# Gamma and beta of the token layernorm: from two GpSimd passes to VectorE scalar-tensor-tensor passes

### What does this kernel compute?

```python
x = jnp.einsum('bnp,pd->bnd', patches, W) + b
mu = jnp.mean(x, axis=-1, keepdims=True)
var = jnp.mean(jnp.square(x - mu), axis=-1, keepdims=True)
x_hat = (x - mu) * jax.lax.rsqrt(var + 1e-05)
h = x_hat * gamma + beta                      # the token layernorm
h = h + attn(_layernorm(h), w_qkv, w_proj, b_proj)
h = h + experts(_layernorm(h), W_router, b_router, experts_inter, experts_out)
```

### What does the change do?

`affine` is gone from GpSimd's list of steps. `front_b` now makes, for each of the three tiles, `(x - mean) * gamma` in one scalar-tensor-tensor pass and `(that) * rstd + beta` in a second, six passes on VectorE in place of the three normalising ones, with one wait on VectorE's own semaphore between the two sets. Two semaphores between VectorE and GpSimd go with it.

```diff
-                def affine(n, beta_too):
-
-                    if beta_too:
-                        b = bet[:T].rearrange("p (a d) -> p a d", a=1).broadcast_to([T, TILES, D])
-                        pool.wait_ge(h0_scaled, n + 1)
-                        pool.tensor_tensor(h0[:T], h0[:T], b, ALU.add).then_inc(h0_made, 1)
-                        return
-                    pool.wait_ge(xhat_made, n + 1)
-                    need(pool, h0_next_moved, 16 * n)
-                    g = gam[:T].rearrange("p (a d) -> p a d", a=1).broadcast_to([T, TILES, D])
-                    pool.tensor_tensor(h0[:T], xn[:T], g, ALU.mult).then_inc(h0_scaled, 1)
-
...
-                    (-8.5, lambda n, parity: affine(n, False)),
-                    (-7.5, lambda n, parity: affine(n, True)),
...
-                FRONT = 10
+                FRONT = 11
...
                     newton(ve, ra, rb, rc, rstd, step)
-                    normalise(xn, xn, mv, rstd).then_inc(xhat_made, 1)
+                    for k in range(TILES):
+                        last = dve.scalar_tensor_tensor(out=xn[:T, k, :], in0=xn[:T, k, :], scalar=mv[:T, k, 0:1],
+                                                        in1=gam[:T], op0=ALU.subtract, op1=ALU.mult)
+                    step(last)
+                    need(dve, h0_next_moved, 16 * n)
+                    for k in range(TILES):
+                        last = dve.scalar_tensor_tensor(out=h0[:T, k, :], in0=xn[:T, k, :], scalar=rstd[:T, k:k + 1],
+                                                        in1=bet[:T], op0=ALU.mult, op1=ALU.add)
+                    last.then_inc(h0_made, 1)
```

More of the change, by code:

```diff
@@ L249, in audio_tower @@
             ln_guess = sem("ln_guess")
-            xhat_made = sem("xhat_made")
             h0_made = sem("h0_made")
@@ L309, in audio_tower @@
             raw_made = sem("raw_made")
-            h0_scaled = sem("h0_scaled")
             h0_next_moved = sem("h0_next_moved")
@@ L881, in front_b @@
                     newton(ve, ra, rb, rc, rstd, step)
-                    normalise(xn, xn, mv, rstd).then_inc(xhat_made, 1)
+                    for k in range(TILES):
[7 more added lines that the diff above has]
+                    last.then_inc(h0_made, 1)
                 def front_c(n):
-                    step, _ = chain(front_own, FRONT, n, 5)
+                    step, _ = chain(front_own, FRONT, n, 6)
                     dve.wait_ge(h0_made, n + 1)
@@ L890, in front_d @@
                 def front_d(n):
-                    step, c = chain(front_own, FRONT, n, 7)
+                    step, c = chain(front_own, FRONT, n, 8)
                     dve.wait_ge(ln_guess, n * 4 + 4)
```

### What does the profiler show before the change?

How to read it: one execution, slowest core, us unless ns; L and a number is a source line. 1 busy time by engine, 2 the same in 40 slices (tenths; PEclk the granted TensorE clock), 3 DMA queues, 4 the chain that set the end, 5 groups by cost and what they waited for, 6 DMA issues and landing times. The chain is left out here.

```text
span 1535.0 us, 24170 instructions
## 1 busy us (share of the span) xinstructions
PE 1237.4 (81%) x8256; PEld 1063.6 (69%) x8256; DVE 889.8 (58%) x2137; ACT 688.1 (45%) x1250; POOL 658.9 (43%) x564
## 2 busy tenths in 40 slices
PE   2378889788788877978798797986416999999997
PEld 2367668577576756757577585774315999999997
DVE  4554766767648676774867667674423444544442
ACT  0156555655546554564655555574302333333230
POOL 4331332543526434351643525442354545554533
PEclk9679789798887987878898897996657999999999
DMA  5111222222322222222222221211312323343422
GB/s 127 48 50 33 59 75 45 61 57 57 73 43 52 61 53 59 44 67 50 49 57 56 73 50 40 52 33 30 89 21 75 81 33 89 93 96 93 103 28 26
DMA packets 77618, 91.48 MB, mean 60 GB/s; under 512 B 27065, under 2 KB 65888, under 8 KB 77368
## 3 DMA queue, kind: packets, MB, share of 16 engines
q1 hardware_dynamic: 60120, 77.53, 19.4%
q0 software_dynamic: 17408, 12.85, 6.6%
HBM read 36.93 MB, written 20.01 MB: 37 GB/s over the span
## 5 line engine op out<-in xcount | busy, mean ns | idle before, releaser
L574 POOL TENSOR_SCALAR_AFFINE_SELECT probs_all<-probs_all 128x512 f32<-128x512 f32 (+1 forms) x192 | 131.8, 687 | 533.0 <-ACT probs_all L707 532.1
L1082 PE MATMUL score<-big,kh 128*128 128x372 f32 (+1 forms) x640 | 225.5, 440 | 114.0 <-DVE probs_all L930 99.5
L1082 PEld LDWEIGHTS score<-big,kh 128*128 128x128 f32 x640 | 128.6, 232 | 167.8 <-DVE probs_all L930 128.1
L930 DVE SCALAR_TENSOR_TENSOR probs_all<-score,probs_all 128x744 f32<-128x744 f32 (+1 forms) x192 | 158.6, 826 | 84.0 <-ACT probs_all L703 57.4
L699 ACT ACTIVATE probs_all<-score 128x744 f32<-128x744 f32 (+1 forms) x192 | 135.3, 705 | 113.5 <-PE score L1082 112.5
L1387 POOL DMA_INDIRECT out<-y,lists x64 | 116.0, 1813 | 141.6 <-DVE y L1480 131.0
L1082 PE MATMUL work<-mel_wa,xa 120*124 120x256 f32 (+1 forms) x384 | 150.6, 392 | 29.9 <-DMA xb<-xa 29.9
L920 DVE TENSOR_SCALAR probs_all<-probs_all 128x744 f32<-128x744 f32 (+1 forms) x192 | 149.8, 780 | 27.5 <-ACT probs_all L699 27.4
L703 ACT ACTIVATE probs_all<-probs_all 128x744 f32<-128x744 f32 (+1 forms) x192 | 142.0, 739 | 48.8 <-DVE probs_all L920 44.9
L589 POOL DMA_INDIRECT table<-entry,place_i x96 | 127.1, 1324 | 59.1 <-issue 33.8
L1082 PE MATMUL work<-mel_wb,xb 120*124 120x256 f32 (+1 forms) x384 | 150.9, 393 | 0.0
(11 more groups left out here) (176 smaller groups left out, 3053.3 us busy)
## 6 DMA issues: line engine op xcount, KB each, us to landing
big<-q_hl SPq DMA_DIRECT2D x256, 46.5 KB, 2.2
probs_all<-in_w_in SPq DMA_DIRECT2D x8, 1024.0 KB
xraw<-in_w_out SPq DMA_DIRECT2D x8, 1024.0 KB
h_next<-h SPq DMA_DIRECT2D x16, 372.0 KB
h_kept<-h_next SPq DMA_DIRECT2D x16, 372.0 KB
out<-h SPq DMA_DIRECT2D x16, 372.0 KB
tokens<-xn SPq DMA_DIRECT2D x16, 372.0 KB
xa<-xa SPq DMA_DIRECT2D x16, 310.6 KB
```

The source lines that it names most:

```text
L574: pool.affine_select(out=a, in_=a, compare_op=ALU.is_ge, fill=0.0, base=0, pattern=pattern, channel_multiplier=-1).then_inc(causal_done, 1)
L930: dve.scalar_tensor_tensor(out=a, in0=x_, scalar=SCALE, in1=a, op0=ALU.mult, op1=ALU.max).then_inc(max_done, 1)
L1082: last = pe.matmul(o, lhs, rhs, start=(t == 0), stop=(t == len(terms) - 1))
```

### How long did it take before?

| what | value |
|---|---|
| time, median of 3 | 1539.11 us (1536.45 to 1540.25) |
| span of the profiled execution | 1535.0 us |
| TensorE busy | 1237.4 us (81%) |
| VectorE busy | 889.8 us (58%) |
| ScalarE busy | 688.1 us (45%) |
| GpSimd busy | 658.9 us (43%) |

### What was expected?

No engine is full; TensorE stops where a chain over ScalarE, VectorE and GpSimd is late. 8 x 1.8 gained less 8 x 1.25 lost gives 4.4 us, plus 1 or 2 us in the first pair: 1534 us, range 1515 to 1556.

### Did it help?

About level: a run takes 0.49% more time than it did.

The change makes the kernel slower: 1546.78 us (median of 8 runs, 1539.84 to 1549.53) against 1539.01 us (median of 8, 1536.16 to 1541.88). The ratio is 1.0049, with a 95% interval of 1.0032 to 1.0066, so 5 to 10 us are lost. The forecast was 5 us faster.

A forecast was written before the change was run, and what follows sets the result against it.

The forecast's parts named there:

- The price of the added passes: VectorE's six passes ahead of the softplus pass: about 1.25 us more a pair, 20 us if unhidden in all 16.
- What GpSimd's passes cost: TensorE's stops for top-two step and mask: removing both GpSimd passes returns about 1.8 and 1.27 us in half the pairs.
- the held clamp: VectorE's clamp pass, stretched to 5.00 us by GpSimd: without the beta pass the top-two stop shrinks by about 1.8 us.
- the mask: TensorE's stop for GpSimd's causal mask: no longer queued behind the gamma pass, it may give back 1.27 us.
- The other side: Stops for GpSimd stay, VectorE's 1.25 us falls on TensorE every pair: about 1559 us; chance of over 0.3% slower 0.35.
- The first pair: The first pair's layernorm, with nothing to hide it, was to add 1 or 2 us of gain.

### Why was the prediction wrong?

**The main cause.** The three passes that VectorE gained run just ahead of the softplus pass that TensorE waits for in each pair; in the pair looked at that stop went from 1.70 to 3.06 us. Moving the three beta passes behind the softplus pass, with all work kept, took the kernel from 1546.8 to 1519.0 us, level with the 1519.3 us of the kernel that has neither GpSimd's passes nor any in their place. So the price of the place is about 28 us. TensorE paid it in two ways. In the profiled executions it stood idle 16.6 us longer than in the kernel without such passes (278.1 to 294.7 us), and was busy 13.9 us longer with the same 8256 matmuls (1237.0 to 1250.9 us), with about 30 us more at 1.2 GHz (415 to 445 us).

**The price of the added passes: the step that failed.** The prediction said 1.25 us a pair, 20 us in all, as delay of TensorE, and put nothing down for TensorE's own speed. The delay was about right. VectorE's work ahead of the softplus pass grew by 1.38 us, from passes of 0.479 us that run three in 1.28 us, where 0.426 us each had been assumed. The stop, summed over the 15 pairs that have it, was 44.3 us after the change against 26.7 us in the kernel without such passes and 22.2 us before: 17.6 us of delay. What was missing is the clock: a stop was priced at its length, and the matmuls that run at the lower clock because of it were left out. Their part was 13.9 us. So the price was 27.5 us (1546.8 less 1519.3) and not 20. That the stop bears on the clock was seen with the passes left in place: ten unneeded products put into it took the time at 1.2 GHz to about 353 us and the kernel to 1522.0 us. The split is rough. Over all executions of the two kernels (8 and 4) the mean clock was 0.859 and 0.863, which is 20 us more at 1.2 GHz, and about 9 us by estimate at the rate of the profiled pair (13.9 us for 30). The Trainium skill ("TensorE: Matmul & The Clock Gate", section "HAM oscillation — how this bites in real kernels") describes matmuls that wait for a DMA's operands, fall to the lower clock and start again at it, and prices that at half of the time at that clock. Half of the 30 us between the two profiled executions is 15 us, an estimate by that page; with 13.9 us the trace agrees.

**What GpSimd's passes cost: right in kind, too large in size.** The prediction gave back 1.8 us for the held clamp and 1.27 us for the mask in half of the pairs, and 1 or 2 us in the first, about 26 us. Taken out alone, the two passes gave 20 us (1539.2 to 1519.3 us), nearly all of it idle time of TensorE (19.5 us in the profiled executions). The holds went as said: in the kernel after, the longest clamp fell from 5.06 to 1.37 us, the waits for the top-two step from 25.0 to 13.1 us, those for the mask from 16.6 to 8.6 us. But the prediction took 8 of the 16 pairs to have the long clamp; in the trace of the kernel before five clamps are held for about 5 us, and three more for 2.1 to 3.7 us. The Trainium skill ("SBUF — State Buffer", section "Who interferes with whom") says that a VectorE instruction that takes the SBUF port pair shared with GpSimd waits for the whole GpSimd instruction if that came first. The clamp of 5.00 us, which starts at 536.30 us in the kernel before, agrees: a mask pass was running on GpSimd then. It stayed held beyond that one instruction, over the three behind it, of which the last is a split of 2.34 us from 538.70 us:

```profile
535.74 0.63 POOL L574 TENSOR_SCALAR_AFFINE_SELECT probs_all<-probs_all 58x464 f32<-58x464 f32 x1
536.33 1.82 POOL L556 TENSOR_TENSOR h<-h,bet 124x768 f32<-124x768 f32 x1
538.10 0.63 POOL L574 TENSOR_SCALAR_AFFINE_SELECT probs_all<-probs_all 128x512 f32<-128x512 f32 x1
```

**The sum.** 26 us back less 20 us paid gave a gain, set at 5 us; 20 us back less 27.5 us paid is a loss of 7.5 us, and 7.8 us was measured. Both measured terms are differences to the kernel without such passes, so they add up by construction.

**The two terms are not independent.** With the three passes added and both GpSimd passes kept, the kernel took 1548.6 us, 9.4 us more than before and not 27.5: the delay alone carries the clamp past most of GpSimd's beta pass, and no clamp takes over 2.33 us. So taking GpSimd's passes out of that kernel was worth nothing clear of the noise (1.8 us). The same alignment works the other way: five products put into the short stop of the kernel before made it slower by 0.5%, as nine clamps instead of five were then held for 4.5 us or more.

**The other side.** The prediction's way to a slower kernel, 1559 us, was that the stops for GpSimd stay and VectorE's 1.25 us falls whole on TensorE in every pair. The second half came true, in 15 of the 16 pairs. The stops for GpSimd did shrink, and the kernel was slower all the same.

**The first pair.** It was to gain 1 or 2 us, as nothing hides its layernorm. Nothing came of it: the normalising for attention starts at 59.72 us after the change, at 59.67 us before. The timeline of the kernel after shows why:

```profile
50.23 5.42 DVE L867 SCALAR_TENSOR_TENSOR xn<-xn,mv,gam 124x256 f32<-124x256 f32 x3
50.61 4.76 POOL L546 TENSOR_TENSOR xb<-xraw,xa 80x994 fp32r<-80x994 f32 x2 [5.88 <-ACT xa L621]
...
59.72 1.06 DVE L849 TENSOR_SCALAR xn<-h,mv,rstd 124x256 f32<-124x256 f32 x3
```

GpSimd, free of gamma and beta, began its split of the next input at 50.61 us instead of 54.66 us, and held the three gamma passes for 5.42 us instead of 1.28.

**What stays open.** How much of the 27.5 us is clock and how much plain delay is known only roughly: 13.9 us longer busy and 16.6 us longer idle in one pair of profiled executions, about 9 us of clock by the mean over all executions. Filling the stops did not settle it: with five products in the short stop of the kernel without GpSimd's passes the 8256 matmuls took 16.3 us less, and the kernel only 2.5 us less, within the noise. Why TensorE then waited longer elsewhere, and why one stop lowers the clock and another does not, was not tried.

### What carries over to other kernels?

When work moves to an engine that feeds TensorE, look for the place in that engine's order where it waits anyway: the same three passes cost about 28 us ahead of the awaited instruction and nothing measurable behind it. Price a longer stop of TensorE by what it does to the granted clock as well as by its length, read idle and busy time apart, and take the clock from several executions. Gains from ending a hold between VectorE and GpSimd depend on which instructions happen to meet, so measure the removal and the addition each alone before adding them up.

### What did the runs show of the hardware?

- Useless matmuls can pay: 160 products in a stop that TensorE had anyway took the kernel from 1546.8 to 1522.0 us, and the mean granted clock from 0.856 to 0.884. They need not: 80 in a shorter stop took the clock from 0.863 to 0.873 and the kernel only from 1519.3 to 1516.8 us, within the noise.
- Scalar-tensor-tensor passes with both tensors in SBUF were held by GpSimd tensor passes (5.42 us for three that take 1.28), while the same operation with one input in PSUM, the softplus pass, was not: in the kernel before, seven of its 192 passes started while a gamma or beta pass ran, and none of the 192 took over 0.933 us.
- GpSimd's hold on a VectorE pass can span several of its instructions: the clamp took 5.00 us while a beta pass of 1.82 us, a mask of 0.63 us and a split of 2.34 us ran back to back.
